# First attention of a two-layer kernel: 1/sum of the softmax goes to the output's layout through DRAM

**Trace summary.** How to read it: one execution, slowest core, us unless ns; L and a number is a source line. 1 busy time by engine, 2 the same in 40 slices (tenths; PEclk the granted TensorE clock), 3 DMA queues, 4 the chain that set the end, 5 groups by cost and what they waited for, 6 DMA issues and landing times. The chain is left out here.

```text
span 3713.6 us, 76513 instructions
## 1 busy us (share of the span) xinstructions
PE 3164.8 (85%) x23839; PEld 2511.1 (68%) x23840; DVE 2612.8 (70%) x7259; ACT 2022.7 (54%) x4933; POOL 1414.4 (38%) x1776
## 2 busy tenths in 40 slices
PE   5999999999999963999981688888888889548998
PEld 3777777677777753699970477777777777547777
DVE  4898888989888856733336678877877877552444
ACT  3666666666666622155540567667666667213443
POOL 1111111111111111277761566666666667214430
PEclk9999999999999965999995899999999989657999
DMA  3000000000000002011113000000000000011111
GB/s 84 1 1 0 0 0 0 0 0 0 0 0 0 1 12 93 14 47 47 46 53 89 1 2 2 1 2 2 1 2 2 1 2 2 29 69 32 39 38 29
DMA packets 75265, 69.39 MB, mean 19 GB/s; under 512 B 17681, under 2 KB 66961, under 8 KB 74401
## 3 DMA queue, kind: packets, MB, share of 16 engines
q1 hardware_dynamic: 53744, 35.79, 3.3%
q0 software_dynamic: 12832, 26.31, 2.6%
q10 hardware_dynamic: 8448, 4.20, 0.4%
HBM read 44.76 MB, written 21.50 MB: 18 GB/s over the span
## 5 line engine op out<-in xcount | busy, mean ns | idle before, releaser
L529 ACT ACTIVATE PN<-duo,nmax 128x512 f32<-128x512 f32 (+3 forms) x1024 | 526.5, 526 | 370.7 <-DVE nmax L415 366.5
L1574 DVE TENSOR_SCALAR PT<-duo 128x384 int32<-128x384 int32 (+1 forms) x768 | 413.5, 593 | 224.8 <-PE duo L1763 217.9
L498 POOL TENSOR_TENSOR RB<-rec,one 128x256 f32<-128x256 f32 x256 | 156.7, 612 | 1089.3 <-DVE rec L423 1089.3
L415 DVE CUSTOM_DVE_ANT_0 duo<-duo,maskW 128x512 f32<-128x512 f32 (+3 forms) x1024 | 470.2, 520 | 32.9 <-PE duo L594 32.7
L1651 ACT ACTIVATE PT<-PT 128x384 f32<-128x384 f32 (+1 forms) x768 | 374.3, 558 | 152.3 <-DVE PT L1574 152.3
L593 PE MATMUL duo<-KH,QS 128*128 128x256 f32 (+2 forms) x1024 | 372.1, 374 | 5.1 <-ACT PN L529 1.7
L614 PE MATMUL duo<-ident,PN 128*128 128x128 f32 x2560 | 360.7, 279 | 12.8 <-DVE PT L436 11.6
L614 PEld LDWEIGHTS duo<-ident,PN 128*128 128x128 f32 x2560 | 277.9, 141 | 92.5 <-DVE PT L436 55.6
L627 PE MATMUL duo<-PT,V 128*64 128x512 f32 (+3 forms) x2048 | 332.0, 445 | 0.2
L436 DVE COPY PT<-duo 128x512 f32<-128x512 f32 x384 | 261.1, 680 | 88.5 <-PE duo L614 83.2
L1472 POOL TENSOR_TENSOR PT<-PT,Dg 128x256 f32<-128x256 f32 x256 | 196.5, 768 | 326.9 <-ACT PT L1651 322.1
(11 more groups left out here) (375 smaller groups left out, 7942.5 us busy)
## 6 DMA issues: line engine op xcount, KB each, us to landing
rows<-hn_h SPq DMA_DIRECT2D x32, 256.0 KB, 2.3
W<-in_w SPq DMA_DIRECT2D x3, 1792.0 KB, 13.0
X<-in_x SPq DMA_DIRECT2D x16, 256.0 KB, 5.5
yg<-ffn SPq DMA_DIRECT2D x16, 256.0 KB, 3.7
yg<-ffn ACTq DMA_DIRECT2D x16, 256.0 KB, 4.1
Y<-in_w SPq DMA_DIRECT2D x2, 2048.0 KB, 10.0
out<-X SPq DMA_DIRECT2D x16, 256.0 KB, 2.3
hg<-rows,idx POOLq DMA_INDIRECT x136, 2.6
```

Source lines behind the costliest of these rows:

```text
L415: ins = nc.vector.tensor_tensor_reduce(out=tile, in0=tile, in1=maskW[:, (NT - 1 - i) * P:S], scale=-1.0, scalar=-MASKED, op0=ALU.add, op1= ...
L529: ins = act.activation(PN[:, h % 4, pc:pc + (i + 1) * P], bank[(3 * h + k) % SRING][:, c:c + (i + 1) * P], ACT.Exp, bias=nmax[:, h % 2, i: ...
L1574: nc.vector.tensor_scalar(PT[:, h % PRING, c:c + w].bitcast(I32), bank[(3 * h + k) % SRING][:, m:m + w].bitcast(I32), 0x7FFFFFFF, None, AL ...
```

**Timings so far.**

| | before |
|---|---|
| median of 3 runs | 3712.04 us (3710.33 to 3717.79) |
| profiled execution | 3715.29 us, span 3713.6 us |
| busy over the span: TensorE, VectorE, ScalarE, GpSimd | 3164.8, 2612.8, 2022.7, 1414.4 us |
| mean granted TensorE clock | 0.912 |
| granted clock from 120 to 1330 us, in the first attention | 1.00 |

**Reference program.**

```python
def _L0_attn_ref(Q, K, V, WQ, WK, WV, WO):
    q = jnp.einsum('bsd,hde->bhse', Q, WQ)
    k = jnp.einsum('btd,hde->bhte', K, WK)
    v = jnp.einsum('btd,hde->bhte', V, WV)
    scores = jnp.einsum('bhse,bhte->bhst', q, k) * q.shape[-1] ** (-0.5)
    scores = jnp.where(causal, scores, -jnp.inf)
    wei = jax.nn.softmax(scores, axis=-1)
    out = jnp.einsum('bhst,bhte->bhse', wei, v)
    out = out.transpose(0, 2, 1, 3).reshape(b, s_q, -1)
    return out @ WO

h = _layernorm(x) * (1 + ca) + sa
x = x + ga * _L0_attn_ref(h, K, V, WQ, WK, WV, WO)
```

**Change tried.** For each pair, one VectorE reciprocal now makes `rec` for both heads. SyncE stores the 2 x 512 values to a DRAM tensor of two slots, `recd0`, in the order of the queries: every value of 4 bytes goes to an address of its own. When the store has landed, SyncE loads each head's row of 512 values into 64 partitions of `RS` by a broadcast. The spread on GpSimd, the sixth unit of transposes and its copy are gone, so the PSUM banks of the transposes alternate over five units per pair.

```diff
@@ -313,9 +313,9 @@
             PN = sb(mem, "PN", [P, 4, SWID])
             PT = sb(mem, "PT", [P, 2, 2, SWID])
             RS = sb(mem, "RS", [P, 2, S])
-            RB = sb(mem, "RB", [P, 2, NT, P])
             OT = sb(mem, "OT", [P, NP0, S])
             gcol = sb(mem, "gcol", [P, 1])
+            recd = nc.dram_tensor("recd0", (2, 2, S), F32, kind="Internal").ap()
             AT = OT[:, NP0 - 1, :]
 
             TILES = [(3, 0, 0, S, 6 * P), (2, 1, 0, 3 * P, 3 * P), (0, 2, 0, 2 * P, 0), (1, 2, 2 * P, 2 * P, P)]
@@ -326,14 +326,14 @@
                      [(0, 2, 2), (0, 3, 2), (1, 2, 2), (1, 3, 2)]]
             R = len(UNITS)
             ON_ACT = (1, 3)
-            NU, NA, ND = R + 1, len(ON_ACT), R + 1 - len(ON_ACT)
-            EVEN_D, ODD_D, EVEN_A, ODD_A = ((R, 0), (2, "q", 4), ("q", 1), (3,))
-
-
-
-            (s_mask, s_blank, s_chain, s_var, s_rstd, s_norm, s_xt, s_h, s_hh, s_hl, s_qp, s_qh, s_ql, s_s, s_mx, s_e, s_rc, s_rb, s_t, s_ta, s_td, s_o,
+            NU, NA, ND = R, len(ON_ACT), R - len(ON_ACT)
+            EVEN_D, ODD_D, EVEN_A, ODD_A = ((0,), (2, "q", 4), ("q", 1), (3,))
+
+
+
+            (s_mask, s_blank, s_chain, s_var, s_rstd, s_norm, s_xt, s_h, s_hh, s_hl, s_qp, s_qh, s_ql, s_s, s_mx, s_e, s_rc, s_rw, s_rs, s_t, s_ta, s_td, s_o,
              s_oc, s_y, s_at, s_ax, s_x, s_gate) = (sem(f"a0_{n}") for n in (
-                 "mask", "blank", "chain", "var", "rstd", "norm", "xt", "h", "hh", "hl", "qp", "qh", "ql", "s", "mx", "e", "rc", "rb", "t", "ta", "td",
+                 "mask", "blank", "chain", "var", "rstd", "norm", "xt", "h", "hh", "hl", "qp", "qh", "ql", "s", "mx", "e", "rc", "rw", "rs", "t", "ta", "td",
                  "o", "oc", "y", "at", "ax", "x", "gate"))
             SRING, TBANK, TRING, YB, O, MISC = 3, 3, 2, bank[5], bank[6], bank[7]
             Y_STEP, ROWS_STEP, X_STEP, XT_STEP = 5, 6, 7, H0 - 5
@@ -347,14 +347,12 @@
                     eng.wait_ge(s_td, (b * NP0 + p) * ND + [v for v in range(NU) if v not in ON_ACT].index(u) + 1)
 
             def unit_target(p, u):
-                if u == R:
-                    return RS[:, p % 2, :]
                 if u == 4:
                     return PT[:, p % 2, :, SCOL[2]:SWID]
                 return PT[:, p % 2, u // 2, (u % 2) * S:(u % 2 + 1) * S]
 
             def unit_bank(p, u):
-                return bank[TBANK + u % TRING]
+                return bank[TBANK + (p * NU + u) % TRING]
 
             def unit_source(p, u):
                 return unit_bank(p, u).rearrange("p (h s) -> p h s", h=2) if u == 4 else unit_bank(p, u)
@@ -386,6 +384,26 @@
                 return b if h == H0 + step else None
 
             with nc.Block() as block:
+                @block.sync
+                def _(sp):
+                    def spread(b, p, first):
+                        slot = p % 2
+                        sp.wait_ge(s_rc, b * NP0 + p + 1)
+                        if not (first and p < 2):
+                            sp.wait_ge(s_oc, b * NP0 + p - 1)
+                        sp.dma_start(recd[slot].rearrange("h (i p) -> p h i", p=P), rec[:, 2 * slot:2 * slot + 2, :],
+                                     allow_slow_non_contiguous=True)\
+                            .then_inc(s_rw, 16)
+                        sp.wait_ge(s_rw, 16 * (b * NP0 + p + 1))
+                        for hh in range(2):
+                            sp.dma_start(RS[64 * hh:64 * hh + 64, slot, :], recd[slot, hh:hh + 1, :].broadcast_to([HD0, S]))\
+                                .then_inc(s_rs, 16)
+
+                    for b in range(B):
+                        for p in range(NP0):
+                            spread(b, p, b == 0)
+                    sp.wait_ge(s_rs, 32 * B * NP0)
+
                 @block.vector
                 def _(dve):
                     def stats(b):
@@ -418,21 +436,23 @@
                             if n != 2:
                                 ins.then_inc(s_mx, 1)
 
-                    def divide(b, h):
-                        dve.wait_ge(s_e, (b * H0 + h + 1) * 3)
-                        nc.vector.reciprocal(rec[:, h % 4, :], rsum[:, h % 4, :]).then_inc(s_rc, 1)
+                    def divide(b, p, first):
+                        dve.wait_ge(s_e, (b * H0 + 2 * p + 2) * 3)
+                        if not (first and p < 2):
+                            dve.wait_ge(s_rw, 16 * (b * NP0 + p - 1))
+                        c = slice(2 * (p % 2), 2 * (p % 2) + 2)
+                        nc.vector.reciprocal(rec[:, c, :], rsum[:, c, :]).then_inc(s_rc, 1)
 
                     def weigh(b, p, first):
                         dve.wait_ge(s_o, b * NP0 + p + 1)
-                        unit_taken(dve, b, p, R)
+                        dve.wait_ge(s_rs, 32 * (b * NP0 + p + 1))
                         if p >= 0 and not first:
                             dve.wait_ge(s_y, (b - 1) * NP0 + p + 1)
                         nc.vector.tensor_tensor(OT[:, p % NP0, :], O, RS[:, p % 2, :], ALU.mult).then_inc(s_oc, 1)
 
                     def take(b, p, u, first):
                         dve.wait_ge(s_t, (b * NP0 + p) * NU + u + 1)
-                        if u != R:
-                            buffer_free(dve, b, p, first)
+                        buffer_free(dve, b, p, first)
                         nc.vector.tensor_copy(unit_target(p, u), unit_source(p, u)).then_inc(s_td, 1)
 
                     def begin(dve):
@@ -456,16 +476,16 @@
                             dve.wait_ge(s_ax, e + 1)
                             xb = X[:, bass.ds(e * NT, NT), :]
                             nc.vector.tensor_tensor(xb, YB.rearrange("p (i d) -> p i d", i=NT), xb, ALU.add).then_inc(s_x, 1)
-                        if h <= H0 and not (first and h == 0):
-                            divide(b, h - 1)
+                        if not odd and h <= H0 and not (first and h == 0):
+                            divide(b, p - 1, first)
                         for u in EVEN_D if not odd else ODD_D:
                             if u == "q":
                                 if p + 1 < NP0:
                                     queries_low(b, p + 1)
                                 elif nxt is not None:
                                     queries_low(nxt, 0)
-                            elif due(p - (2 if u == R else 1), first):
-                                take(b, p - (2 if u == R else 1), u, first)
+                            elif due(p - 1, first):
+                                take(b, p - 1, u, first)
                         if nxt is not None:
                             if h == XT_STEP - 7:
                                 stats(nxt)
@@ -489,14 +509,6 @@
                         norm_pool(pool, s_var, s_rstd, 1)
 
                     def step(pool, b, h, first, nxt):
-                        if h < H0:
-                            pool.wait_ge(s_rc, b * H0 + h + 1)
-                            if not (first and h < 4):
-                                pool.wait_ge(s_t, (b * NP0 + h // 2 - 1) * NU)
-                            hh = h % 2
-                            wide = rec[:, h % 4, :].unsqueeze(2).broadcast_to([P, NT, HD0])
-                            pool.tensor_tensor(RB[:, (h // 2) % 2, :, hh * HD0:(hh + 1) * HD0], wide, one[:, :].unsqueeze(2).broadcast_to([P, NT, HD0]),
-                                               ALU.mult).then_inc(s_rb, 1)
                         if nxt is not None and h == XT_STEP - 6:
                             norm_pool(pool, s_var, s_rstd, nxt + 1)
 
@@ -534,11 +546,7 @@
 
                     def take(b, p, u, first):
                         act.wait_ge(s_t, (b * NP0 + p) * NU + u + 1)
-                        if u == R:
-                            if not (first and p < 2):
-                                act.wait_ge(s_oc, b * NP0 + p - 1)
-                        else:
-                            buffer_free(act, b, p, first)
+                        buffer_free(act, b, p, first)
                         act.activation(unit_target(p, u), unit_source(p, u), ACT.Copy).then_inc(s_ta, 1)
 
                     def begin(act):
@@ -597,18 +605,10 @@
 
                     def transposes(b, p, us, first):
                         for u in us:
-                            if u == R:
-                                pe.wait_ge(s_rb, b * H0 + 2 * p + 2)
-                            else:
-                                pe.wait_ge(s_e, (b * H0 + 2 * p + (1 if u < 2 else 2)) * 3)
+                            pe.wait_ge(s_e, (b * H0 + 2 * p + (1 if u < 2 else 2)) * 3)
                             n = p * NU + u - TRING
                             if not (first and n < 0):
                                 unit_taken(pe, b, n // NU, n % NU)
-                            if u == R:
-                                for i in range(NT):
-                                    last = nc.tensor.transpose(unit_bank(p, u)[:, i * P:(i + 1) * P], RB[:, p % 2, i, :], ident[:, :])
```

(5 more changed lines are left out.)

**Effect.** The kernel now needs 4.7% more time.

| | before | after |
|---|---|---|
| median | 3712.68 us (4 runs) | 3887.07 us (3884.75 to 3891.73) |
| ratio after / before | | 1.0469, 95% interval 1.0451 to 1.0487 |
| weighing multiply, mean distance of two | 9.74 us | 11.11 us |

The change costs 174 us. The 128 weighing multiplies stand between 93.4 and 1329.9 us before and between 93.8 and 1504.5 us after, so a pair takes (1504.5 - 93.8) / 127 = 11.11 us instead of 9.74, and 127 x 1.37 = 174 us is all of it. What follows in the kernel is as long as it was, within 2 us.

What follows compares the result with a forecast made beforehand. The prediction took TensorE to bound the first attention: 128 pairs x 0.52 us of removed transposes take off 67 us, with the added transfers hidden, giving about 3645 us, between 3615 and 3690.

Steps and rivals of the forecast that it cites:

- TensorE sets the pace and wins by the removal: First attention: TensorE, busy 395.83 of 400 us, stays the limit; dropping four transposes saves 0.52 us per pair, 67 us.
- the transfers are hidden: First attention, per pair: store and loads of 1/sum take 5 to 9 us, inside the slack, so they cost nothing.
- 16.6 us of slack: First attention: time from a pair's reciprocals (704.70) to its weighing multiply two periods later (721.3), for both transfers.
- The way to the other side: First attention: 4-byte pieces at some 150 ns make stores of 12 us set the pace, about 4030 us; slower had chance 0.12.
- The period of 9.52 us in that sum: First attention: one pair's time between weighing multiplies, 702.25 to 711.77; stores of 12 us exceed it, adding 128 x 2.5 us.

**Why the prediction was wrong.**

**The cause.** The kernel is 174 us slower because SyncE waits about 9.2 us until it knows that the store of 1/sum to DRAM has landed, and it handles one pair at a time: store, wait, two loads, next store. A round takes about 11 us, longer than the 9.3 us per pair that the kernel took with the transfers left out, and 127 periods grew from 9.74 to 11.11 us. The store is slow because its values of 4 bytes are written side by side. With the same 1024 values stored 512 bytes apart (and the loads taken from elsewhere) SyncE waited 2.2 us per store and the kernel took 3659.4 us; with the 4 KB stored in pieces of 32 bytes, and the loads as they were, it waited 1.1 us and the kernel took 3662.93 us. Both are faster than the kernel before (3708.48 and 3717.01 us beside them).

**That TensorE sets the pace and wins by the removal** held in kind. With the transfers left out the kernel took 3668.06 us beside 3717.01 us. The size was off: 0.52 us per pair was taken from the start of the transposes to the start of the next matmuls. With them, those matmuls began 0.75 us after the begin of the last query matmul; without them they begin 0.32 us after it, so 0.43 us go on the timeline and 0.41 us by the mean period: 49 us measured, 67 predicted.

**That the transfers are hidden** is the step that failed, first by its price for the store. The prediction took 28 ns per packet from a queue whose packets carry 497 bytes on the average (4.20 MB in 8448), so 1.8 us for 64 packets on each engine, and the landing of a transfer with 512-byte rows, and estimated 5 to 9 us for store and loads together. The engines' share was no underestimate: the store's 4-byte packets took 9 ns each, and store and loads together kept the engines busy for 2.05 us per pair. But the busy share ends with the packets, and the wait ends with the news that the writes are done: one store's packets had all begun 3.4 us after its issue, and its landing was known 9.4 us after it; the loads landed 4.0 us after their issue (median). Nor does only SyncE wait: the weighing multiply waited for its loads 45 times, 121.6 us together.

**That 16.6 us of slack are enough** left out a second condition, and this one decides. The slack bounds the way of one pair from reciprocal to multiply, and 9.4 and 4.0 us would still have fitted into it. But the transfers of all pairs go through one loop on SyncE, and its round must be shorter than a period. With 128 neighbouring values per store the wait was still 6.8 us, the round about 8.2 us, and the kernel took 3672.57 us: hidden. With 9.2 us the round is about 11 us and nothing hides it. Breaking the loop alone didn't help: with the loads issued by GpSimd, and SyncE not waiting for its store, the kernel took 3913.97 us, and one pair's store and loads were seen to take 21.7 us together, more than the slack.

**The way to the other side that the prediction named**, stores one pair at a time that set the pace, is what happened, but not for the reason given, a fixed cost of some 150 ns per piece of 4 bytes. No run shows such a cost: with half the pieces, 512 in 2 KB, SyncE waited 9.2 us as well and the kernel took 3892.23 us, and 1024 pieces lying apart waited 2.2 us. The period of 9.52 us in that sum was one pair's; the mean was 9.74 us.

The Trainium skill, "DMA: Bandwidth & Descriptors", section "Specifications", says that SDMA does a read-modify-write below 512 bytes. The runs here fit such a cost only where small writes lie close together: stores of 4-byte pieces 512 bytes apart and of 32-byte pieces, all below that size, waited 2.2 and 1.1 us. The Trainium skill, "DMA: Bandwidth & Descriptors", section "Rules for kernel authors", says that a last dimension that isn't contiguous becomes one descriptor per element. This trace agrees: the queue has (207344 - 53744) / 128 = 1200 packets more per pair with a store of 1024 values and loads of 128 rows, and (92656 - 53744) / 128 = 304 with the store in 128 pieces of 32 bytes, 896 fewer, as 1024 - 128.

What stays open: how far apart 4-byte writes must lie to be quick (only 4 and 512 bytes were tried, so it is open too whether the pieces of 32 bytes are quick by their size or by their distance), what the slow ones wait for (that neighbours wait for each other in DRAM is argued from the runs, not shown), and what held back the loads that GpSimd issued (in one period their packets had ended 2.9 us after the issue, and their completion came 7.6 us later, with that of a store issued 0.62 us ahead of them).

**What to carry to other kernels.**

Price a transfer by the landing of one of the same shape, above all where it scatters values of a few bytes side by side; busy shares and packet counts of the queues don't show how long after the last packet the issuer learns that the writes are done. Where one engine issues a transfer, waits, and issues the next, work out two sums: the latency against the slack of one item, and the whole round of the loop against the period.

**What the runs showed of the hardware that was not expected.**

A store of 128 values of 4 bytes into one run of 512 bytes kept its issuer waiting 6.8 us, one of 1024 such values 512 bytes apart 2.2 us, and one of 128 pieces of 32 bytes side by side 1.1 us. Twice as many neighbouring values, 1024 in 4 KB instead of 512 in 2 KB, took no longer: 9.2 us both. Most of it came after the packets: those of one full store had ended 3.4 us after its issue, and it was known to have landed after 9.4 us. Loads issued 0.62 us behind such a store on another queue were known to have landed only with it, 10.5 us after their issue, though their packets had ended after 2.9 us.
